# Keys and queries from three f32r products of split parts, in a fused attention and mixture-of-experts kernel

### What is the reference?

```python
# x: (32, 256, 128) float32
q = (x @ wq).reshape(B, T, 2, 4, 128)               # 8 heads, 2 groups
k_lat = (x @ wk_down).reshape(B, T, 2, 32)          # 32 latents a group
v_lat = (x @ wv_down).reshape(B, T, 2, 32)
k, v = k_lat @ wk_up, v_lat @ wv_up
y = softmax(causal(q @ k.T * 128 ** -0.5)) @ v      # per head
x = layernorm(x + y.reshape(B, T, 1024) @ wo)
# then: norm, mix and residual; norm; router softmax over 8 experts,
# top 2 of them, silu(x @ w1 + b1) @ w2 + b2 weighted; residual; layernorm
```

### Which lines change?

The transposed batch is kept in two buffers and transposed one batch earlier. ScalarE copies it out of PSUM twice, once in f32 (xT) and once rounded to f32r (xT_hi); POOL subtracts the two into xT_lo at the start of its step. The key and query weights are split in the same way ahead of the loop, by VectorE. Each f32 product of keys and queries becomes three f32r products that add up in PSUM: hi by hi, hi by lo, lo by hi. The values' product still reads xT in f32.

```diff
@@ -127,7 +127,10 @@
         up_sb = sb("up_sb", [LAT, 2, P])
         vec_sb = sb("vec_sb", [36, P])
         upT = sb("upT", [P, 2, LAT])
-        wk_rep = sb("wk_rep", [P, GROUPS, REP, LAT])
+        wk_hi = sb("wk_hi", [P, GROUPS, REP, LAT], F32R)
+        wk_lo = sb("wk_lo", [P, GROUPS, REP, LAT], F32R)
+        wq_hi = sb("wq_hi", [P, HEADS, LAT], F32R)
+        wq_lo = sb("wq_lo", [P, HEADS, LAT], F32R)
         average = sb("average", [P, P])
         ones_col = sb("ones_col", [P, LAT])
         wvo = sb("wvo", [P, GROUPS, P])
@@ -167,7 +170,9 @@
         probsT = sb("probsT", [P, GROUPS, 3, REP, P], part=attention)
         xq = sb("xq", [P, 2, QT, D], part=attention)
         xr = sb("xr", [P, 2, QT, D], part=attention)
-        xT = sb("xT", [P, T], part=attention)
+        xT = sb("xT", [P, 2, T], part=attention)
+        xT_hi = sb("xT_hi", [P, 2, T], F32R, part=attention)
+        xT_lo = sb("xT_lo", [P, 2, T], F32R, part=attention)
         q_sb = sb("q_sb", [P, 2, GROUPS, T], part=attention)
         k_sb = sb("k_sb", [P, 2, GROUPS, T], part=attention)
         v_sb = sb("v_sb", [P, 2, QT, GROUPS, LAT], part=attention)
@@ -303,9 +309,9 @@
-        SET_DVE = 17
+        SET_DVE = 20
...
-        LAG = dict(before=2, after=8, first=3)
+        LAG = dict(before=3, after=8, first=3)
@@ -323,7 +329,7 @@
             sem, d, per, k = {
                 "k": (k_read, 1, 1, 1), "q": (q_read, 1, 1, 1), "x2t": (x2t_read, -4, 1, 1),
                 "ct": (ct_read, -3, 1, 1),
-                "v": (v_read, 1, 1, 1), "m1": (b_dve, -3, B_DVE, 2), "xt": (xt_read, 2, 1, 1),
+                "v": (v_read, 1, 1, 1), "m1": (b_dve, -3, B_DVE, 2), "xt": (xt_read, 3, 1, 1),
                 "wvo": (a_dve, -2, A_DVE, 1)}[name]
             found = [(sem, b.shift(d), per, k)]
             if name == "v":
@@ -369,7 +375,7 @@
             sp.dma_start(rw_sb[:], router_w).then_inc(w_in[2], 16)
 
             def step(i):
-                c, p = i.shift(3), i.shift(3).parity
+                c, p = i.shift(4), i.shift(4).parity
                 if c.exists():
                     wait(sp, xt_done, c.n(1, -1))
                     sp.dma_start(xq[:, p], x_t[dyn(c)]).then_inc(xq_in[p], 16)
@@ -406,7 +412,7 @@
             for n in range(EXPERTS):
                 sp.dma_start(queue_d[SPARE + n * BLOCK:SPARE + (n + 1) * BLOCK, :].rearrange("(m p) d -> p m d", p=P),
                              pad_rows[:]).then_inc(pads_sent, 16)
-            in_fours(sp, NB, step, before=3, after=8, first=3)
+            in_fours(sp, NB, step, before=4, after=8, first=3)
 
             sp.wait_ge(plan_dve, 1)
             for e in range(EXPERTS):
@@ -540,6 +546,12 @@
             def step(b):
                 even = b.parity == 0
                 q = b.pair_shift(-4)
+                d = b.shift(2)
+                if d.exists():
+                    wait(pool, xt_read, d.n(1, 1))
+                    wait(pool, q_done, d.n(1, -1))
+                    pool.tensor_tensor(xT_lo[:, d.parity], xT[:, d.parity], xT_hi[:, d.parity], ALU.subtract
+                                       ).then_inc(xt_split, 1)
                 if even:
                     fetch(q)
                 c, old = b.shift(-3), b.shift(-4)
@@ -724,10 +736,14 @@
                     return
                 o = ring("k", 0, b)
                 ring_free(pe, "k", 0, b)
-                wait(pe, xt_read, c.n(1, 1))
+                wait(pe, xt_split, c.n(1, 1))
+                hi, lo = xT_hi[:, c.parity], xT_lo[:, c.parity]
                 for g in range(GROUPS):
-                    ins = mm(o[:, g * T:(g + 1) * T], wk_rep[:, g].rearrange("p r l -> p (r l)"), xT[:],
-                             start=True, stop=True)
+                    w_hi, w_lo = (w[:, g].rearrange("p r l -> p (r l)") for w in (wk_hi, wk_lo))
+                    at = o[:, g * T:(g + 1) * T]
+                    mm(at, w_hi, hi, start=True, stop=False)
+                    mm(at, w_hi, lo, start=False, stop=False)
+                    ins = mm(at, w_lo, hi, start=False, stop=True)
                 ins.then_inc(k_done, 1)
 
             def queries(c, b):
@@ -735,9 +751,13 @@
                     return
                 o = ring("q", 0, b)
                 ring_free(pe, "q", 0, b)
+                hi, lo = xT_hi[:, c.parity], xT_lo[:, c.parity]
                 for g in range(GROUPS):
-                    ins = mm(o[:, g * T:(g + 1) * T], absq[:, g * REP:(g + 1) * REP].rearrange("p r l -> p (r l)"),
-                             xT[:], start=True, stop=True)
+                    w_hi, w_lo = (w[:, g * REP:(g + 1) * REP].rearrange("p r l -> p (r l)") for w in (wq_hi, wq_lo))
+                    at = o[:, g * T:(g + 1) * T]
+                    mm(at, w_hi, hi, start=True, stop=False)
+                    mm(at, w_hi, lo, start=False, stop=False)
+                    ins = mm(at, w_lo, hi, start=False, stop=True)
                 ins.then_inc(q_done, 1)
 
             def values_and_logits(c, old, b):
@@ -752,7 +772,7 @@
                     ins.then_inc(lg_done, 1)
                 if c.exists():
                     for t in range(QT):
-                        ins = mm(o[:, t * GROUPS * LAT:(t + 1) * GROUPS * LAT], xT[:, t * P:(t + 1) * P],
+                        ins = mm(o[:, t * GROUPS * LAT:(t + 1) * GROUPS * LAT], xT[:, c.parity, t * P:(t + 1) * P],
                                  wkv_sb[:, 1].rearrange("p g l -> p (g l)"), start=True, stop=True)
                     ins.then_inc(v_done, 1)
 
@@ -852,7 +872,7 @@
                 values_and_logits(b.shift(1), b.shift(-4), b)
                 mixed(b.shift(-3), b)
                 project_out(b.shift(-2), b.pair_shift(-3) if b.parity == 0 else None, b)
-                x_to_columns(b.shift(2), b)
+                x_to_columns(b.shift(3), b)
 
             in_fours(pe, NB, step, **LAG)
 
@@ -981,8 +1001,13 @@
                 exps(b, 1, 2)
                 move(c, v_read, b, "v", 1, v_sb[:, p].rearrange("p t g l -> p (t g l)"), v_done, pv_done, c.n(8, -8))
                 subtract(b.shift(1), 0)
-                d = b.shift(2)
-                move(d, xt_read, b, "xt", 1, xT[:], xt_done, v_done, d.n(1))
+                d = b.shift(3)
+                if d.exists():
+                    wait(act, xt_done, d.n(1, 1))
+                    wait(act, v_done, d.n(1, -1))
+                    o = ring("xt", 1, b)
+                    cp(xT_hi[:, d.parity], o[:, 0:T])
+                    cp(xT[:, d.parity], o[:, 0:T]).then_inc(xt_read, 1)
                 d = b.shift(-4)
                 if d.exists():
                     wait(act, b_pool, d.n(B_POOL, 5))
@@ -1059,9 +1084,13 @@
             link(v.tensor_scalar(bcol[:, 0, :], bcol[:, 0, :], vecT[:, 33:34], None, ALU.mult))
             link(v.tensor_scalar(bcol[:, 1, :], bcol[:, 1, :], vecT[:, 35:36], None, ALU.mult))
 
-            link(v.tensor_copy(wk_rep[:], wkv_sb[:, 0].unsqueeze(2).broadcast_to([P, GROUPS, REP, LAT])))
+            wk_all = wkv_sb[:, 0].unsqueeze(2).broadcast_to([P, GROUPS, REP, LAT])
+            link(v.tensor_copy(wk_hi[:], wk_all))
+            link(v.tensor_tensor(wk_lo[:], wk_all, wk_hi[:], ALU.subtract))
             dve.wait_ge(set_pe, 4)
             link(v.tensor_scalar(absq[:].rearrange("p h l -> p (h l)"), bank[4][:, 0:HEADS * LAT], SCALE, None, ALU.mult))
+            link(v.tensor_copy(wq_hi[:], absq[:]))
+            link(v.tensor_tensor(wq_lo[:], absq[:], wq_hi[:], ALU.subtract))
             dve.wait_ge(set_pe, 6)
             v.tensor_tensor(c1[:], bank[6][:, 0:P], mixb_bc[:], ALU.add)
             link(v.tensor_copy(rb[:], bank[6][:, P:P + EXPERTS]))
```

More of the change, by code:

```diff
@@ L264, in build @@
         names = ("w_in0 w_in1 w_in2 w_in3 w_in4 const_ready set_pe set_act set_dve xq_in0 xq_in1 xr_in0 xr_in1 "
-                 "xt_done xt_read k_done k_read q_done q_read v_done v_read s_done max_done sub_dve sub_act "
+                 "xt_done xt_read xt_split k_done k_read q_done q_read v_done v_read s_done max_done sub_dve sub_act "
                  "fill_done exp_done pv_done yl_read sums_out sums_in rec_done rec_out rec_in yl_scaled wvo_done "
@@ L281, in build @@
         const_ready, set_pe, set_act, set_dve = (S[n] for n in "const_ready set_pe set_act set_dve".split())
+        xt_split = S["xt_split"]
         xt_done, xt_read, k_done, k_read = (S[n] for n in "xt_done xt_read k_done k_read".split())
```

### What does the profiler show before the change?

How to read it: one execution, slowest core, us unless ns; L and a number is a source line. 1 busy time by engine, 2 the same in 40 slices (tenths; PEclk the granted TensorE clock), 3 DMA queues, 4 the chain that set the end, 5 groups by cost and what they waited for, 6 DMA issues and landing times.

```text
span 848.9 us, 28789 instructions
## 1 busy us (share of the span) xinstructions
PE 697.8 (82%) x8257; PEld 619.4 (73%) x8258; DVE 620.4 (73%) x2176; ACT 523.2 (62%) x1295; POOL 489.6 (58%) x715
## 2 busy tenths in 40 slices
PE   5699999999999999999996706999999999991000
PEld 4577888888788787887875606999999999990000
DVE  2447698999999999999986673677777777673564
ACT  1456787777777777777762215666666666660433
POOL 2002445777777777777776671555555555564455
PEclk9889999999999999999996557999999999996555
DMA  5012332421212212222121032222222222222665
GB/s 131 20 28 71 96 101 78 129 72 52 74 57 62 70 49 71 62 57 71 55 58 52 32 96 62 77 76 72 77 78 75 71 74 69 75 63 74 186 186 148
DMA packets 99787, 65.99 MB, mean 78 GB/s; under 512 B 20114, under 2 KB 90361, under 8 KB 99720
## 3 DMA queue, kind: packets, MB, share of 16 engines
q1 hardware_dynamic: 91016, 48.09, 21.5%
q0 software_dynamic: 8704, 17.06, 6.1%
HBM read 41.18 MB, written 24.97 MB: 78 GB/s over the span
## 4 chain that ended last, share of the span: by engine, by line
PE 45%; POOL 21%; issue 16%; DVE 8%; DMA 4%; ACT 3%; POOLq 2%; SPq 1%; DVEq 1%; ACTq 0%
PE bank L896 14%; POOL queue_scratch L516 6%; PE scores L884 4%; PE bank L688 4%; PE scores L885 4%; PE scores L886 4%; POOL rs L526 3%; DMA yv<-y_scratch 2%; PE bank L703 2%; PE scores L663 2%; PE bank L872 2%; POOL r L534 2%; PE bank L707 2%; POOL x L571 2%; PE bank L729 2%
## 5 line engine op out<-in xcount | busy, mean ns | idle before, releaser
L590 POOL DMA_INDIRECT y_scratch<-yb,dest x144 | 140.0, 972 | 121.0 <-DVE gate_b L1362 95.4
L1012 ACT ACTIVATE hT<-scores,b_cur 128x256 f32<-128x256 f32 x288 | 113.1, 475 | 75.9 <-PE scores L886 75.9
L932 ACT ACTIVATE probsT<-bank 128x512 f32<-128x512 f32 x192 | 113.3, 608 | 49.3 <-PE bank L688 49.3
L896 PE MATMUL bank<-w_sb,hT 128*128 x1152 | 140.2, 275 | 0.0
L896 PEld LDWEIGHTS bank<-w_sb,hT 128*128 128x128 f32 x1152 | 134.2, 192 | 0.0
L688 PE MATMUL bank<-ident,diff 128*128 128x128 f32 x768 | 118.2, 284 | 1.0 <-ACT ys L958 1.0
L1078 DVE TENSOR_REDUCE negm<-scores 128x4 f32<-128x1024 f32 x64 | 78.2, 1222 | 35.7 <-PE scores L673 35.6
L688 PEld LDWEIGHTS bank<-ident,diff 128*128 128x128 f32 x768 | 84.6, 142 | 20.3 <-issue 12.5
L942 ACT ACTIVATE diff<-scores,negm 128x256 f32<-128x256 f32 (+1 forms) x256 | 87.2, 434 | 6.9 <-DVE negm L1079 6.8
L884 PE MATMUL scores<-zT_hi,w_cur 128*128 128x256 f32 x288 | 87.2, 303 | 0.1
L885 PE MATMUL scores<-zT_lo,w_cur 128*128 128x256 f32 x288 | 81.4, 283 | 0.0
(11 more groups left out here) (204 smaller groups left out, 1740.2 us busy)
## 6 DMA issues: line engine op xcount, KB each, us to landing
xb<-queue_scratch SPq DMA_DIRECT2D x72, 132.0 KB, 2.2
rec_bc<-recips_scratch SPq DMA_DIRECT2D x128, 64.0 KB
yv<-y_scratch SPq DMA_DIRECT2D x32, 256.0 KB, 3.2
xq<-in_L_attn_x SPq DMA_DIRECT2D x32, 128.0 KB, 2.6
xr<-in_L_attn_x SPq DMA_DIRECT2D x32, 128.0 KB, 2.3
w_sb<-in_L_ffn_w SPq DMA_DIRECT2D x16, 256.0 KB, 3.1
out<-o_sb SPq DMA_DIRECT2D x16, 256.0 KB, 2.2
y_scratch<-yb,dest POOLq DMA_INDIRECT x144
```

The costliest lines, as they stand in the source:

```text
L590: pool.indirect_dma_start(out=y_d, out_offset=bass.IndirectOffsetOnAxis(ap=dest[:, p, m:m + 1], axis=0), in_=yb[:, p, m, :], in_offset=Non ...
L896: ins = mm(bank[4 + p][:, m * P:(m + 1) * P], hT[:, p, f, m * P:(m + 1) * P], w2_sb[:, bass.ds(e, 1), f, :].rearrange("p e d -> p (e d)"), ...
L932: nc.scalar.activation(probsT[:, g, f].rearrange("p r k -> p (r k)"), ring(f"f{f}", g, c)[:], ACT.Exp).then_inc(exp_done, 1)
L1012: nc.scalar.activation(hT[:, p, f, :], bank[2 * p + f // 2][:, (f % 2) * BLOCK:(f % 2 + 1) * BLOCK], ACT.Silu, bias=b1_cur[:, p, f:f + 1]) ...
```

### How long did it take before?

| what | value |
|---|---|
| time, median of 3 runs | 850.33 us (846.34 to 852.05) |
| the profiled execution: time / span | 850.69 us / 848.9 us |
| TensorE (PE) busy | 697.8 us, 82% |
| VectorE (DVE) busy | 620.4 us, 73% |
| ScalarE (ACT) busy | 523.2 us, 62% |
| GpSimd (POOL) busy | 489.6 us, 58% |
| chain that ended last, by engine | PE 45%; POOL 21%; issue 16%; DVE 8% |

### Faster or slower?

Change in run time: +1.8%.

| | before | after |
|---|---|---|
| time, median | 849.92 us (4 runs) | 864.38 us (4 runs, 862.72 to 866.79) |
| ratio after to before | | 1.018, 95% interval 1.0154 to 1.0205 |
| the profiled execution: time / span | 850.69 / 848.9 us | 864.35 / 862.6 us |

What follows compares the result with a forecast made beforehand. Attention was taken as bound by TensorE from 30 to 150 us, then by POOL to 300 us and for about half of the ten batches after. Early -4 us, POOL +15 us, with some contention +12 us: 862 us, range 843 to 875.

Steps and rivals of the forecast that it cites:

- Which engine leads: Attention stage: TensorE's products lead the chain from 30 to 150 us, POOL almost wholly from 150 to 300 us.
- The price of the subtract: POOL's queue in the attention stage: 0.63 us for the subtract plus 0.3 us for two waits, about 0.9 us a batch.
- its second term: POOL's queue: two more waits for the subtract, estimated at 0.3 us a batch.
- How many batches pay: Attention stage: eleven batches between 150 and 300 us and half of the next ten, say seventeen at +0.9 us: +15 us.
- What the products save: TensorE's key and query products: 1.73 us becomes 1.3 us, 0.4 us a batch; about ten early batches give -4 us.
- the forecast of -4 + 15 + 1 = +12: Whole kernel: early batches -4 us, POOL-led batches +15 us, some contention on top, +12 us in all.
- The way to the other side: Attention stage: subtract fits POOL's gaps, TensorE gains 0.4 us in 32 batches, 13 us: 837 us; over 1% faster 0.18.

### Why was the prediction right, and where a step was off?

**The cause.** In the middle of the attention stage (the 13th to the 29th batch by ScalarE's copies of the keys) POOL's own queue sets the pace. The subtract (0.74 us) with its two waits lengthened a batch from 13.21 to 14.18 us, and that is the whole loss: without the subtract, and with all the rest of the change kept, the kernel took 849.07 us beside 849.04 for the kernel before. It is the fullness of the queue and not this instruction: with the subtract kept and two other POOL instructions cut by 0.9 us together, the kernel took 852.61 us. And from 250 to 380 us POOL waited for no other engine, in the kernel before as in the changed one.

**Which engine leads.** The prediction read the leader from the chain of waits by stage: TensorE up to 150 us, POOL behind that, although the busy shares are 82% for TensorE and 58% for POOL. That held. POOL's share misleads twice: it is an average over the whole kernel, and its gaps of 0.2 to 0.5 us between instructions are its own queue's waits and issues, which fill its step without counting as busy.

**The price of the subtract.** Put at 0.63 us of instruction and 0.3 us of waits, 0.9 us a batch, it measured 0.97 between the two kernels, and 14.18 - 13.29 = 0.89 against the changed kernel without it. The sum held and its second term did not: the two waits cost next to nothing, and POOL's other instructions became longer in their place. From 250 to 380 us (busy us, mean ns, then idle before), in the kernel before:

```profile
L564 POOL TENSOR_TENSOR x<-x 128x256 f32 x10 | 7.4, 736 | 0.0
L522 POOL TENSOR_SCALAR ve<-mv 128x2 f32<-128x2 f32 x10 | 2.2, 222 | 0.8
```

and in the changed kernel:

```profile
L576 POOL TENSOR_TENSOR x<-x 128x256 f32 x9 | 7.5, 837 | 0.0
L553 POOL TENSOR_TENSOR xT_lo<-xT,xT_hi 128x256 fp32r<-128x256 f32 x9 | 6.7, 749 | 0.2
L528 POOL TENSOR_SCALAR ve<-mv 128x2 f32<-128x2 f32 x9 | 3.9, 432 | 0.8
```

The subtract takes 0.75 us with 0.02 us of idle time before it. The tiny ve grew by 0.21 us, x by 0.10 and the second ve by 0.07, and the other product x shrank by 0.09: 0.29 us together. That the 0.3 us came out at the right size is luck; what the longer ones met is told below, with the hardware.

**How many batches pay.** This step failed: the prediction let POOL lead for eleven batches and for "about half of the ten after them", seventeen in all. The whole stretch from the 13th copy of the keys on paid, nineteen batches: 15.6 us in sixteen and 3.1 us in the last three, 18.6 us in place of 15. A chain that changes between two engines before the change is no measure of how long the longer queue will lead after it: in the kernel before POOL waited for no other engine from 250 to 380 us, though the chain left it in part, and from 300 to 440 us the chain of the changed kernel runs on POOL's lines.

**What the products save.** Also mis-sized: eight f32 passes in 1.73 us became twelve f32r products in 1.51 us, not in the 1.3 us that was estimated, so 0.22 us a batch and not 0.4. The kernel before had the figure: in its FFN stage twelve such products take 1.49 us. The early batches did gain 5.6 us in the profiled executions, more than the 4 forecast, but not all by the products: before, the granted clock was 0.89 from 20 to 84 us, with pieces of that stretch at 1.2 GHz, and after it was 1.00. From the 8th to the 12th copy of the keys, at full clock in both, a batch took 12.84 us before and 12.67 after. With the products alone turned back to f32 the early batches lost 3.1 us, again in part by the clock (0.95 from 20 to 84 us), and the kernel took 869.21 us, 5 us more than the changed one. The two errors, of the cost and of the gain, partly cancel: -5.6 + 18.6 = +13.0, with 0.8 us of a later start 13.8, beside the forecast of -4 + 15 + 1 = +12. That the total came so near is luck in part: a gain that is partly the clock's stands beside a loss of more batches than were counted.

**Slack in POOL's gaps.** The way to the other side, that the subtract would fit into POOL's gaps, is refuted by its smallest dose: the subtract cut to 2 of its 256 columns still cost 3.7 us over the kernel without it.

**What was not forecast.** Taking the subtract off POOL does not bring the kernel below the one before: without it the kernel took 849.07 us and not the 843 expected. In its profiled execution the early batches are 4.4 us shorter than in the kernel before, but the first copy of the keys comes 0.6 us later, the middle ones are 1.3 us longer (13.29 against 13.21 us a batch) and the last three 0.5 us longer; the span is 0.9 us shorter. POOL's queue is still the one that leads in the middle, and some of its instructions are longer there: from 250 to 380 us rs took 1.19 us where it took 1.04, and one ve 0.40 us where it took 0.19. Why these became longer was not isolated. VectorE stands right behind POOL: with the subtract moved to VectorE, and that engine's loop shifted so that its jumps do not stall, the kernel took 853.96 us at 13.43 us a batch, and the chain then runs through VectorE's reductions.

### What carries over to other kernels?

When work moves from a busy engine to one with a lower share, read the leader of the chain for each stage, and count an instruction on an in-order queue with what it does to its neighbours: 0.74 us on POOL cost 0.9 to 1.0 us a batch, and saving 0.2 us on TensorE in the same batch was worth nothing. Where two queues are almost equally long, price the added work for every batch of the stage, not for the batches that the old chain gives to that engine. If a new instruction in a hardware loop costs several times its length, look at the jumps of that loop before blaming the instruction.

### What did the runs show of the hardware?

**A loop's jump can stall by its place in the instruction stream.** With the subtract in VectorE's loop, three jumps back cost 3.4 to 3.8 us each, 11.1 us together, with 47 instruction packets in place of 33. With 110 idle increments ahead of the same loop the stalls were gone, the packets were 33 and the kernel was 8.2 us faster (853.96 against 862.15 us). TensorE's clock followed: behind each stall the granted clock was 0.50, which is 1.2 GHz, for over 2 us (244.5 to 247, 302.5 to 305, 357 to 360 us), and 0.97 in the mean of 180 to 380 us, where it was 1.00 without the stalls. The Trainium skill, "Runtime: NRT & Kernel Launch", section "Instruction fetch mechanics", says that most engines hold two pages of 256 instructions each and that a branch whose target lies outside them must first fetch it. The two runs agree with that: only the place of the loop differed. How the loop lay over the pages was not read from any row.

**VectorE and POOL hold each other up.** In the kernel before, VectorE's product of 128x32 elements takes 0.62 us beside POOL's of 0.61, and both end at about the same time (timeline, start us, duration us):

```profile
257.57 0.61 POOL L571 TENSOR_TENSOR x<-cen,rs 128x256 f32<-128x256 f32 x1 [0.34 <-POOL rs L526]
257.61 0.62 DVE L1204 TENSOR_TENSOR picked<-first_hot,place 128x32 f32<-128x32 f32 x1
```

In the changed kernel the same product takes 0.19 us in the mean of 150 to 400 us, and another is held: VectorE's ylT takes 1.08 us where it took 0.66 to 0.69, and then POOL's tiny ve takes 0.60 us where it took 0.22:

```profile
258.23 0.73 POOL L576 TENSOR_TENSOR x<-x 128x256 f32 x1
258.43 1.08 DVE L1132 TENSOR_TENSOR ylT<-rec_bc,ys 128x512 f32<-128x512 f32 x1
259.04 0.60 POOL L528 TENSOR_SCALAR ve<-mv 128x2 f32<-128x2 f32 x1
```

The Trainium skill, "SBUF — State Buffer", section "Terms", has VectorE and GpSimd share a pair of ports that one of them locks for a whole instruction while the other waits; the trace agrees with it. So a new POOL instruction moves such meetings, and part of what an edit gives or takes in a batch is that: in the changed kernel ylT took 0.92 us in the mean of 150 to 400 us and not 0.68, and ve 0.44 us and not 0.22. No run changed such a meeting by itself.
